# Four graph layers in one kernel: probability scaling moved to GpSimd, a two-step Newton correction, constants computed later, another order

**Profile.** How to read it: one execution, slowest core, us unless ns; L and a number is a source line. 1 busy time by engine, 2 the same in 40 slices (tenths; PEclk the granted TensorE clock), 3 DMA queues, 4 the chain that set the end, 5 groups by cost and what they waited for, 6 DMA issues and landing times.

```text
span 143.0 us, 3905 instructions; the slowest of 8 cores (141.0 to 143.1 us)
## 1 busy us (share of the span) xinstructions
PE 131.1 (92%) x1468; PEld 118.0 (82%) x1468; DVE 108.7 (76%) x275; ACT 103.9 (73%) x342; POOL 70.0 (49%) x106
## 2 busy tenths in 40 slices
...
## 3 DMA queue, kind: packets, MB, share of 16 engines
...
## 4 chain that ended last, share of the span: by engine, by line
PE 85%; DVE 10%; issue 2%; ACT 1%; POOL 0%; DVEq 0%; POOLq 0%
PE psum L797 68%; PE psum L800 17%; DVE rstd L581 1%; DVE pT L636 1%; DVE rsquare L579 1%; DVE row L703 1%; DVE stats L694 1%; DVE row L718 1%; DVE psum L728 1%; DVE negmax L623 0%; DVE w0k L670 0%; DVE summed L765 0%; DVE rsquare L577 0%; DVE w0k L680 0%; DVE nm L674 0%
## 5 line engine op out<-in xcount | busy, mean ns | idle before, releaser
L514 ACT ACTIVATE expS<-psum,negmax 128x128 f32<-128x128 f32 x128 | 35.7, 410 | 3.4 <-DVE negmax L623 2.7
L636 DVE SCALAR_TENSOR_TENSOR pT<-adjT,psum 128x512 f32<-128x512 f32 x32 | 21.1, 681 | 6.3 <-PE psum L800 6.1
L374 POOL TENSOR_TENSOR loT<-xT,hiT 128x256 fp32r<-128x256 f32 x22 | 16.0, 741 | 19.6 <-ACT hiT L465 19.6
L623 DVE TENSOR_REDUCE negmax<-psum 128x4 f32<-128x512 f32 x32 | 20.5, 682 | 6.5 <-PE psum L797 6.5
L800 PE MATMUL psum<-ident,expS 128*128 128x128 f32 x128 | 17.9, 275 | 0.0
L800 PEld LDWEIGHTS psum<-ident,expS 128*128 128x128 f32 x128 | 14.3, 140 | 1.6 <-issue 0.6
L439 POOL TENSOR_TENSOR loT<-outT,hiT 128x256 fp32r<-128x256 f32 x6 | 4.3, 735 | 17.0 <-ACT hiT L561 17.0
L465 ACT ACTIVATE hiT<-xT 128x256 fp32r<-128x256 f32 x24 | 9.6, 428 | 3.0 <-DVE xT L748 1.5
L797 PE MATMUL psum<-kT,qT 32*128 32x128 f32 x256 | 9.5, 284 | 0.0
L797 PEld LDWEIGHTS psum<-kT,qT 32*128 32x128 f32 x256 | 8.0, 186 | 1.3 <-issue 0.8
L401 POOL TENSOR_TENSOR xT<-xT,outT 128x256 f32<-128x256 f32 x8 | 5.8, 734 | 5.8 <-DVE outT L662 5.7
...
## 6 DMA issues: line engine op xcount, KB each, us to landing
...
```

What stands on the lines that cost most here:

```text
L374: start(eng.tensor_tensor(loT[q][:, n], xT[q][:, n], hiT[q][:, n].bitcast(fp32), ALU.subtract))\
L514: last = start(act(expS[:, t % EXPS, m, :], tiles[:, n, m // G, m % G, :], ACT.Exp, bias=negmax[:, n, m:m + 1]))
L623: start(eng.reduce_max(negmax[:, n, :], tiles[:, n].rearrange("p c g j -> p (c g) j"), axis=AX.X, negate=True)).then_inc(done[kind], 1)
L636: start(eng.scalar_tensor_tensor(out=pT[:, t % OUTS].rearrange("p c g i -> p c (g i)"), in0=merged(adjT[q][:, :, :]), scalar=least, in1=ps ...
```

**Timings so far.**

- time, median of 3 runs (lowest to highest): 144.74 us (144.73 to 144.75)
- profiled execution's own time; its span: 144.66 us; 143.0 us (cores 141.0 to 143.1)
- TensorE (PE) busy: 131.1 us, 92%
- VectorE (DVE), ScalarE (ACT), GpSimd (POOL) busy: 108.7, 103.9, 70.0 us
- PE busy in the 20 us from 40, 60, 80, 100 us: 19.90, 18.73, 20.00, 20.00 us
- PE busy in 130 to 143 us: 4.38 us
- scaling of probabilities on DVE (`b_p1`, `b_p2`), 8 times: 425 ns (groups 0, 1), 476 ns (groups 2, 3)
- ScalarE writes the high part of W0v; of W0q; of W0k: from 4.83; from 8.49; from 9.83 us
- DVE writes the low part of W0v; of W0q; of W0k: from 5.54; from 9.15; from 10.50 us
- last matmul ends; last VectorE instruction ends: 135.39; 140.06 us

**Task.**

```python
def layer0(x, adj):                      # 8 heads
    scores = Q @ K.T / sqrt(32) + a[:, None] + c[None, :] + b_g + log(adj + 1e-9)
    return softmax(scores) @ V + x
def layer1(x, adj):                      # one head
    attn = softmax(where(adj == 0, -1e18, (x Wq + bq) @ (x Wk + bk).T / 16)); attn = where(adj == 0, 0, attn)
    x = x + (attn @ x) @ Wc
    return (x - mean(x)) * rsqrt(var(x) + 1e-5) * gamma + beta
def layer2(x, adj):                      # one head, rank-one logits
    f = x @ fc_w.T + fc_b
    logits = leaky(q(f)[:, None] + k(f)[None, :] + (1 - adj) * -1e9)
    return softmax(logits) @ f + x
def layer3(x, adj):                      # 8 heads
    out = softmax(Q @ K.T / sqrt(32) + log(clip(adj, 1e-8))) @ V
    y = x + out @ Wo.T + bo
    return (y - mean(y)) * rsqrt(var(y) + 1e-5) * gamma + beta
```

**Modification.** It has four parts. The product of the probabilities of layers 1 and 2 with the inverse of their sums goes from one VectorE operation on a group to two GpSimd operations, one for each graph; VectorE keeps the reciprocal, as a job of its own (`b_r1`, `b_r2`). Newton's step is computed from `half = -0.5 * (var + eps)`, which `b_stats` and `c_stats` now write, and then takes two dependent steps instead of three, each by operations on one column of one graph. The constant jobs `s_vec` on TensorE stand behind the first projections. The rest of the list is in another order, with other PSUM banks. The list is shown by its first and last lines and by the lines that hold the jobs named here.

```diff
@@ -38,62 +38,62 @@
 ORDER = """
-    a_hi.0.1 a_hi.0.0 w0_hi.0.0 s_vec.0.3@3 a_lo.0.0 a_lo.0.1 w0_lo.0.0 w0_hi.0.1 s_vec.0.1@0 a_V.0.1@1 a_V.0.0@2
-    s_vecout.0.1 w0_lo.0.1 a_Q.0.1@0 p_scale.0.0 a_vout.0.1 w0_hi.0.2 a_vout.0.0 w0_lo.0.2 s_vecout.0.3 a_split.0.0
-    a_hi.1.0 a_hi.1.1 a_lo.1.0 a_Q.0.0@1 a_qout.0.1 a_lo.1.1 a_K.0.0@2 a_qout.0.0 a_kout.0.0 a_K.0.1@3 a_kout.0.1
...
-    c_zn.1.0 C_sum.3.1@1 C_inv.3.1 C_sum.3.0@0 c_norm.1.0 c_O.2.0@2 C_val.3.0@3 C_inv.3.0 C_val.3.1@0 c_stats.2.0
-    C_div.3.0 C_div.3.1 c_guess.2.0 c_ohi.3.0 c_ohi.3.1 c_olo.3.0 c_gain.1.0 c_olo.3.1 c_zn.2.0 c_O.3.0@0 c_O.3.1@1
-    c_norm.2.0 c_stats.3.0 c_guess.3.0 c_stats.3.1 c_centre.3.0 c_guess.3.1 c_centre.3.1 c_zn.3.0 c_zn.3.1 c_gain.2.0""".split()
+    a_hi.0.0 a_hi.0.1 w0_hi.0.0 w0_lo.0.0 a_lo.0.1 w0_hi.0.1 a_lo.0.0 w0_lo.0.1 a_V.0.1@0 a_V.0.0@1 w0_hi.0.2
+    a_Q.0.0@3 a_vout.0.0 a_vout.0.1 p_scale.0.0 a_hi.1.0 w0_lo.0.2 a_split.0.0 a_qout.0.0 a_lo.1.0 a_Q.0.1@2
+    a_qout.0.1 a_hi.1.1 a_K.0.1@0 a_K.0.0@1 a_kout.0.0 a_lo.1.1 a_kout.0.1 a_rows.0.0@3 a_hi.2.0 a_Q.1.1@2 a_K.1.0@1
...
+    A_max.0.0 s_qkout.0.0 s_vec.0.1@1 A_turn.0.1@2 A_mul.0.2 s_vecout.0.1 A_mul.0.1 a_K.2.0@3 A_exp.0.3 w_lo.0.1
+    b_hi.1.1 A_turn.2.0@3 A_mul.2.2 A_mul.2.0 A_res.1.0 A_score.3.0 b_exp1.0.0 b_hi.1.0 b_r1.0.0 A_score.3.1 A_max.3.2
+    A_max.3.1 A_sum.2.0@0 w_lo.0.2 A_exp.3.1 b_p1.0.0 p_mask.1.0 b_lo.1.1 A_max.3.0 s_vec.0.3@3 b_lo.1.0 b_PT.0.0@2
...
+    c_olo.1.1 c_ohi.2.0 C_sum.3.1@3 c_olo.2.1 C_sum.3.0@0 c_olo.2.0 c_O.1.0@2 C_inv.3.1 C_inv.3.0 c_vout.3.0
+    c_stats.1.0 C_val.3.0@1 C_val.3.1@0 C_div.3.1 C_div.3.0 c_O.2.0@3 c_guess.1.0 c_zn.1.0 c_ohi.3.1 c_stats.2.0
+    c_ohi.3.0 c_olo.3.0 c_olo.3.1 c_bias.3.0 c_O.3.0@0 c_norm.1.0 c_guess.2.0 c_zn.2.0 c_O.3.1@2 c_norm.2.0
+    c_stats.3.0 c_stats.3.1 c_centre.3.1 c_guess.3.1 c_guess.3.0 c_centre.3.0 c_gain.1.0 c_gain.2.0 c_zn.3.1 c_zn.3.0""".split()
@@ -220,10 +220,13 @@
                                                                ("rsquare", 1), ("rstd", 1)))
 
         shift = per_group("shift", [P, G])
+        half = {k: per_group(f"half{k}", [P, G]) for k in "13"}
+        guess, square, root = (lambda k, q, g, t=t: t[k][q][:, g, 0:1] for t in (rguess, rsquare, rstd))
 
         w0_loaded = {k: sem(f"w0{k}_loaded") for k in "VQK"}
         w1_loaded, w2_loaded, w3_loaded = sem("w1_loaded"), sem("w2_loaded"), sem("w3_loaded")
         columns_loaded, spread_loaded, rows_loaded = sem("columns_loaded"), sem("spread_loaded"), sem("rows_loaded")
+        halved = {k: sem(f"halved{k}") for k in "13"}
         w1k_loaded, w3o_loaded = sem("w1k_loaded"), sem("w3o_loaded")
         xT_loaded, adj_loaded, adjT_loaded = ([sem(f"{n}_loaded_{q}") for q in range(GROUPS)]
                                               for n in ("xT", "adj", "adjT"))
@@ -426,6 +429,13 @@
                     for c in range(C):
                         ins = start(eng.tensor_scalar(xT[q][:, c], xT[q][:, c], b3o_all[:, c:c + 1], 1.0, ALU.add,
                                                       ALU.mult))
+                    ins.then_inc(done[kind], 1)
+                elif kind in ("b_p1", "b_p2"):
+                    k = kind[-1]
+                    gate.wait_ge(*end_of(f"b_r{k}", q))
+                    for g in range(G):
+                        ins = start(eng.tensor_scalar(prob[q][:, g, :], prob[q][:, g, :], rtotal[k][q][:, g:g + 1], 1.0,
+                                                      ALU.mult, ALU.mult))
                     ins.then_inc(done[kind], 1)
                 elif kind == "c_gain":
                     gate.wait_ge(*end_of("c_norm", q, n))
@@ -571,16 +581,6 @@
                 ins.then_inc(dve_chain, 1)
                 gate.wait_ge(dve_chain, links[0])
 
-            def newton(k, q, part):
-
-                guess, square, root = (t[k][q][:, part, 0] for t in (rguess, rsquare, rstd))
-                link(start(eng.scalar_tensor_tensor(out=square, in0=guess, scalar=-0.5, in1=guess, op0=ALU.mult,
-                                                    op1=ALU.mult)))
-                link(start(eng.scalar_tensor_tensor(out=square, in0=mv[k][q][:, part, 1], scalar=LN_EPS, in1=square,
-                                                    op0=ALU.add, op1=ALU.mult)))
-                return start(eng.scalar_tensor_tensor(out=root, in0=square, scalar=1.5, in1=guess, op0=ALU.add,
-                                                      op1=ALU.mult))
-
             for w in W1c_split:
                 eng.memset(w[:, :, D + 1:D + 2].bitcast(fp32), 0.0)
             link(eng.memset(picks[:, :, :], 0.0))
@@ -673,13 +673,10 @@
                     link(ins)
                     start(eng.reduce_max(nm["1"][q][:, :], prob[q][:, :, :], axis=AX.X, negate=True))\
                         .then_inc(done[kind], 1)
-                elif kind in ("b_p1", "b_p2"):
+                elif kind in ("b_r1", "b_r2"):
                     k = kind[-1]
                     gate.wait_ge(*end_of(f"b_exp{k}", q))
-                    link(start(eng.reciprocal(rtotal[k][q][:, :], total[k][q][:, :])))
-                    start(eng.tensor_tensor(prob[q][:, :, :], prob[q][:, :, :],
-                                            rtotal[k][q][:, :].unsqueeze(2).broadcast_to([P, G, P]), ALU.mult))\
-                        .then_inc(done[kind], 1)
+                    start(eng.reciprocal(rtotal[k][q][:, :], total[k][q][:, :])).then_inc(done[kind], 1)
                 elif kind == "b_ptout":
                     gate.wait_ge(adjT_loaded[q], 16)
                     gate.wait_ge(*end_of("b_PT", q))
@@ -696,29 +693,38 @@
                     for g in graphs:
                         ins = start(eng.bn_aggr(mv[k][q][:, g, :], stats[k][q][:, g, :]))
                     ins.then_inc(done[kind], 1)
-                elif kind == "b_zn":
-                    gate.wait_ge(*end_of("b_guess", q))
-                    link(newton("1", q, slice(0, G)))
-                    for g in range(G):
-                        ins = start(eng.tensor_scalar(row[q][:, g, :], ps_of["b_ctx", q, n][:, g * D:(g + 1) * D],
-                                                      mv["1"][q][:, g, 0:1], rstd["1"][q][:, g, 0:1], ALU.subtract,
-                                                      ALU.mult))
-                    ins.then_inc(done[kind], 1)
-                elif kind == "c_zn":
-                    gate.wait_ge(*end_of("c_guess", q, n))
-                    link(newton("3", q, span(q, n)))
-                    if q < LAST:
-                        start(eng.scalar_tensor_tensor(out=shift[q][:, :], in0=mv["3"][q][:, :, 0], scalar=-1.0,
-                                                       in1=rstd["3"][q][:, :, 0], op0=ALU.mult, op1=ALU.mult))\
-                            .then_inc(done[kind], 1)
-                        continue
-                    gate.wait_ge(spread_loaded, 16)
-                    gate.wait_ge(*end_of("c_centre", q, n))
-                    for at, g in enumerate(graphs_of(q, n)):
-                        ins = start(eng.scalar_tensor_tensor(out=row[q][:, g, :],
-                                                             in0=ps_of["c_O", q, n][:, at * D:(at + 1) * D],
-                                                             scalar=rstd["3"][q][:, g, 0:1], in1=wide("be3"),
-                                                             op0=ALU.mult, op1=ALU.add))
+                    gate.wait_ge(*end_of(kind, q, n))
+                    part = slice(graphs[0], graphs[-1] + 1)
+                    start(eng.tensor_scalar(half[k][q][:, part], mv[k][q][:, part, 1], LN_EPS, -0.5, ALU.add, ALU.mult))\
+                        .then_inc(halved[k], 1)
+                elif kind in ("b_zn", "c_zn"):
+                    k = "1" if kind[0] == "b" else "3"
+                    graphs = range(G) if k == "1" else graphs_of(q, n)
+                    gate.wait_ge(*end_of("b_guess" if k == "1" else "c_guess", q, n))
+                    gate.wait_ge(halved[k], end_of("b_stats" if k == "1" else "c_stats", q, n)[1])
+                    for g in graphs:
+                        ins = start(eng.tensor_scalar(square(k, q, g), guess(k, q, g), guess(k, q, g), half[k][q][:, g:g + 1],
+                                                      ALU.mult, ALU.mult))
+                    link(ins)
+                    for g in graphs:
+                        ins = start(eng.tensor_scalar(root(k, q, g), square(k, q, g), 1.5, guess(k, q, g), ALU.add, ALU.mult))
+                    link(ins)
+                    if k == "1":
+                        for g in graphs:
+                            ins = start(eng.tensor_scalar(row[q][:, g, :], ps_of["b_ctx", q, n][:, g * D:(g + 1) * D],
+                                                          mv["1"][q][:, g, 0:1], root("1", q, g), ALU.subtract, ALU.mult))
+                    elif q < LAST:
+                        for g in graphs:
```

(60 more changed lines are left out.)

13 lines of the change are left out of this document (added).

**Effect.** Run time went up by 0.95%.

The changed kernel takes 146.06 us (median of 9 runs, 145.31 to 146.56) against 144.74 us before. The ratio on the same chip is 1.0095, with a 95% interval of 1.0075 to 1.0114: slower by 1.3 us, where 144.1 us was forecast and the range ended at 145.5 us. Some executions of the kernel before, and one of a variant of it, take 158 to 161 us, with two or more cores at a granted clock of about 0.82; the ratios leave such long executions out.

The account below looks back on a forecast made before the run. The prediction took TensorE to bound the kernel, with only 2.4 us of waiting to win between its first matmul and last job. Start +0.3, middle -0.3 and end -0.6 us summed to -0.6 us: 144.1 us, range 142.9 to 145.5 us.

Parts of the forecast that it names:

- End: -0.6 us: Behind the last matmul, all serial: two shorter last Newton steps, half an excess of 0.95 us, less other store order; -0.6 us.
- The shorter Newton step: At the end: each of the two last Newton steps loses one operation with its handover, about 0.19 us, together 0.4 us.
- The stretch of 0.95 us: At the end: one last Newton step took 1.11 us, its twin 0.16 us; half the excess may go or come back elsewhere.
- Start: +0.3 us of waiting and no gain: First projections could start at about 6.3 us, but constant jobs return later and the second projection meets its weights; +0.3 us.
- The bill: At the start: the constant jobs' 1.57 us on TensorE come back later, where that engine is full.
- Middle: -0.3 us: VectorE loses 8 scalings, about 3.6 us, and a Newton step shortens before the normalised row; TensorE waits 0.3 us less.
- late probabilities: GpSimd's longer queue delivers probabilities late; two 1.1 us waits, no end gain, 146.4 us; chance of slower by over 0.2% 0.32.

**Why the prediction was wrong.**

**The main cause.** The other order of the jobs let a GpSimd multiplication and an addition of 1.3 us each (the gain and shift of the normalised rows of group 1) start 0.06 us before two VectorE subtractions on which the last output projection waits. In the kernel before they had ended 0.76 us ahead. Each subtraction took 1.50 us instead of 0.42 us, on all eight cores, so the pair lasted 2.92 us instead of 0.76 us. TensorE waited 2.3 us for them, and 1.0 us of that is left when nothing stretches them, as VectorE does two other jobs first. With the GpSimd job held until the subtractions were done, a pair of kernels that differ in nothing else took 144.03 and 145.69 us: without the collision the kernel is 1.7 us shorter. That is what holding the job wins in all. The collision by itself takes 2.2 us of VectorE's time, and holding the job costs some 0.8 us behind VectorE's last instruction (a median of 3.7 us to the end of the span instead of 3.0 us). The same collision made in the kernel before, by one wait on GpSimd, brought it from 144.7 to 146.96 us. Without the collision, and without the second fault below, the change is about 0.4% faster (ratio 0.9964, 0.9932 to 0.9996), near the 0.6 us that the prediction had summed.

**How it could have been read.** The profile before had the effect in it. A VectorE operation on one column took 1.11 us where its twin took 0.16 us, and ended with the GpSimd operation beside it (138.41 and 138.39 us). The prediction saw this, put it down to that one Newton step, and priced it at 0.95 us at most. Three earlier Newton steps of that profile show it as well: these operations, started at 57.49, 67.97 and 75.71 us with GpSimd at work beside them, took 0.61, 0.59 and 1.18 us instead of 0.16 us. The prediction did not ask which other VectorE operations with both inputs in SBUF lie on the last chain, nor what the new list puts beside them. The Trainium skill, page "SBUF — State Buffer", section "Who interferes with whom", says that a VectorE instruction with two SBUF inputs and a GpSimd instruction that reads SBUF exclude each other for the whole instruction, and that the order of issue decides which one waits. The trace agrees: 1.50 us against 0.42 us for the subtraction, which started 0.06 us after the GpSimd operation, while a VectorE operation with one input in PSUM kept its 0.48 us beside a GpSimd operation of the same kind.

**End: -0.6 us, the step that failed.** The prediction took the end as the work behind the last matmul alone, and let GpSimd touch one Newton step there. It put nothing down for the subtractions just ahead of it, and so the sign of the whole came out wrong. VectorE's queue passes their delay on in full: its last instruction ends 6.05 us after the second subtraction in the kernel before, on every core and also when the collision is added there, and 5.4 us after it with the changed code, again on every core and with the collision or without. So 0.65 us were won behind the subtractions, about what was counted, and 2.2 us were lost in them. Within the 0.65 us two terms were mis-sized. The shorter Newton step was to win 0.19 us each time. From its start to the operation behind it, it took 0.65 us before and takes 0.61 us now, since the one-column operations last 0.27 and 0.21 us where the old ones lasted 0.15 and 0.16 us: 0.04 us each. The stretch of 0.95 us, of which half was counted, is gone altogether: the new operations keep 0.21 us beside a GpSimd operation.

**Start: +0.3 us of waiting and no gain.** The sum is about right, the place is not. The second projection was to wait for its weights. On the slowest core it was the first projection that waited, 1.1 us for the high part of its weights, which ScalarE wrote from 5.90 us and not from 4.83 us, as its load had landed later; on the other cores this wait is 0.4 us or none. The first attention scores begin at 13.6 us on the median core of the kernel before and at 13.3 us on that of the changed one, but at 15.10 and 15.15 us on the slowest core, which sets the time: nothing was won there. The constant jobs come later, at 0.36 and 0.46 us instead of the 1.57 us that they took at the start. The bill counted them at the old price. With them put back ahead of the first projections the kernel took 146.83 us: putting them back does not cure the loss.

**Middle: -0.3 us, not won.** The wait for the normalised row fell from 1.1 to 0.5 us, more than was counted, but TensorE now waits 1.1 us for probabilities scaled by GpSimd. Between the first projections and the last output projections its waits are 1.4 us before and 1.6 us after. The rival that the prediction named, late probabilities, is real. With the changed code on the job list of the kernel before TensorE waits 1.8 us for them in four places and the kernel takes 147.84 us. The new list hides all but one of these waits. The runs do not part the scaling from the new Newton step in that 3 us. The rival's 146.4 us lies near the measured 146.06 us by luck: two such waits with nothing won at the end would give 146.9 us, there is only one of them, and the loss lies elsewhere.

**A second fault, not foreseen.** The new list puts a GpSimd product that reads a late-landing tensor ahead of a small job on which the second group's scores wait. Where the tensor lands early TensorE does not wait; on three cores of the profiled execution it waited 1.6, 1.0 and 0.3 us. The time is that of the slowest core, so the latest of eight landings can set it; in the profiled execution it did not, as the slowest core was late from its first 15 us on. Moving the product took the time from 146.06 to 145.69 us. The two were not timed side by side, and the intervals of their ratios overlap (1.0075 to 1.0114 and 1.0038 to 1.0094), so 0.4 us is only a rough price. In a kernel that differed from the changed one by the held GpSimd job alone, one core waited 2.4 us for this, its granted clock fell to the lower level, and it came out over 5 us longer than its neighbours. Two more of its four executions had such a long core; no trace shows why.

The parts together: +1.7 us from the collision, about +0.4 us from the late tensor, and -0.8 us for all the rest (144.81 to 144.03 us on one chip, 0.5 us by the ratio), against a measured +1.3 us. These are differences of a chain of kernels, so they have to add up; the first is the firm one, as it was timed against its twin on one chip. The first and the last both hold the 0.8 us that holding the job costs, with opposite signs.
